# A gate formed one step ahead, reordered and padded products, and a stage's loads moved into the stage in front

## The diff under test

The weights of stage c, two of its chunks, its constant tiles and the folding of the layer norm's scale into `w_in` move into stage b (class `Next`); stage c takes over tiles of stage b (`ahead`) for the mean's weights, the constants, x2 and the padded convolution inputs. In stage c VectorE forms the gate of the next chunk at the end of a step. POOL has one order for all steps. PE forms the mean between two projections, and from chunk 18 on both projections come behind variance and tap sum. The product with 64 columns becomes one with 128 (both halves hold the same weights), and the product over 64 rows one over 128, with zeros in the other half. ACT takes tanh earlier from chunk 18 on.

```diff
+class Next:
+    def __init__(self, nc, ctx, d):
...
+        self.w_x_hi = [sb(f"w_x_hi{g}", [2 * HI, NBC + NDT]) for g in range(2)]
+        self.w_in_hi = sb("w_in_hi", [P, 2, 2 * HI])
...
 # attention_and_mlp, sync
             for s in range(CHUNKS + LATE):
+                if s == 8:
+                    sp.wait_ge(following.cleared, 1)
+                    for dst, src in following.loads:
+                        sp.dma_start(dst[:], src).then_inc(following.w_loaded, DMA)
+                if s == CHUNKS + 1:
+                    sp.wait_ge(x2_ready, CHUNKS)
+                    for p in range(2):
+                        sp.wait_ge(x2_stored[p], DMA)
+                        sp.wait_ge(y_stored[p], DMA)
+                        sp.wait_ge(taps_stored[p], 2 * TAP_DMAS * DMA)
+                    for i in range(2):
+                        load_chunk(sp, d, Chunk(0, 0, i), following.taps, following.y, x1, following.in_loaded)
 # attention_and_mlp, gpsimd: five memsets in its first step (ones, w_x_hi, taps)
 # attention_and_mlp, vector
+            def fold_following():
+                w_in, w_in_hi, bias_in = following.w_in, following.w_in_hi, following.bias_in
+                dve.wait_ge(following.w_loaded, DMA * len(following.loads))
+                dve.wait_ge(following.bias_ready, 1)
+                nc.vector.tensor_copy(bias_in[:, 0:2], next_bias[:, 0:2])
+                nc.vector.tensor_copy(bias_in[0:P, 2:4], next_bias[0:P, 2:4])
+                nc.vector.tensor_scalar(following.b_half[:], following.b_sa[:], 0.5, None, ALU.mult)
+                for h in range(2):
+                    for g in range(2):
+                        last = nc.vector.tensor_scalar(w_in_hi[:, h, HI * g:HI * (g + 1)], w_in[:, h, LO:C],
+                                                       following.ln_gb[:, h, 0:1], None, ALU.mult)
+                last.then_inc(following.w_in_copied, 1)
+                dve.wait_ge(following.w_in_copied, 1)
+                for h in range(2):
+                    last = nc.vector.tensor_scalar(w_in[:, h], w_in[:, h], following.ln_gb[:, h, 0:1], None, ALU.mult)
+                last.then_inc(following.w_folded, 1)
+
             def step(k):
                 ahead, half = k.q // 2 + 1, k.q % 2 * (VTAPS // 2)
+                if k.q == TOTAL + 2:
+                    fold_following()
                 if k.back(5).is_real:
                     copy_taps(k.back(5))
 # attention_and_mlp, tensor: the 20 small products of the bias, at the end of step TOTAL + 1
+                if k.q == TOTAL + 1:
+                    bias_of_following()
 # gate_and_scan_inputs, gpsimd
             def step(k):
                 if k.s == CHUNKS + 2:
                     clear_below()
-                if k.s >= REORDERED and k.back(1).is_real:
-                    sum_squares(k.back(1))
                 if k.is_real:
                     times_gate(k)
-                if k.s < REORDERED and k.back(1).is_real:
+                if k.back(1).is_real:
                     sum_squares(k.back(1))
                 if k.is_real:
                     add_gated(k)
 # gate_and_scan_inputs, vector
+                if k.is_first:
+                    gate_of(k)
                 if now.is_real:
                     center(now)
-                if k.is_real:
-                    gate_of(k)
                 if 0 <= m < LAST:
                     conv(m, half, half + 7)
                 if now.is_real:
                     normalize(now)
                 if 0 <= m < LAST:
                     conv(m, half + 7, half + 9)
+                if k.back(-1).is_real:
+                    gate_of(k.back(-1))
 # gate_and_scan_inputs, scalar, steps from REORDERED on
                     nc.scalar.preload_act_table_set("silu_and_others")
+                    if k.back(-1).is_real:
+                        tanh_of(k.back(-1))
                     if k.s > REORDERED:
...
-                    if k.back(-1).is_real:
-                        tanh_of(k.back(-1))
                     return
 # gate_and_scan_inputs, tensor
-                    lanes, at = ((slice(0, LO), slice(0, LO)), (part(k.q % 2), slice(LO, C)),
-                                 (slice(0, P), slice(2 * P, 3 * P)), (slice(0, P), slice(3 * P, 4 * P)))[t]
+                    lanes, w = ((slice(0, LO), w_in[:, :, 0:LO]), (slice(0, 2 * HI), w_in_hi[:]),
+                                (slice(0, P), w_in[:, :, 2 * P:3 * P]), (slice(0, P), w_in[:, :, 3 * P:4 * P]))[t]
...
-                last = nc.tensor.matmul(xd_ps[0:NBC + NDT, 0:rows * WW], w_x[part(g), 1],
-                                        u_hi[m % 2][part(g), 0:rows].rearrange("p r w -> p (r w)"), start=False, stop=True)
+                last = nc.tensor.matmul(xd_ps[0:NBC + NDT, 0:rows * WW], w_x_hi[g][:],
+                                        u_hi[m % 2][:, 0:rows].rearrange("p r w -> p (r w)"), start=False, stop=True)
...
-                if k.s >= REORDERED and k.back(1).is_real:
-                    variance(k.back(1))
+                first, second = (0, 1), (2, 3)
+                if k.s >= REORDERED:
+                    first, second = (), (0, 1)
                 if k.back(2).is_real:
-                    project(k.back(2), (0, 1))
-                if k.s < REORDERED and k.back(1).is_real:
+                    project(k.back(2), first)
+                if k.back(1).is_real:
                     variance(k.back(1))
                 if k.back(-1).is_real:
                     sum_taps(k.back(-1))
-                if 0 <= k.back(2).s < OWN:
-                    project(k.back(2), (2, 3))
+                projects = k.back(2).is_real and (k.s >= REORDERED or 0 <= k.back(2).s < OWN)
+                if projects:
+                    project(k.back(2), second[0:1])
                 if k.is_real:
                     mean(k)
+                if projects:
+                    project(k.back(2), second[1:2])
                 if k.back(6).is_convolved:
                     x_proj(k.back(6))
```

More of the change, by code:

```diff
@@ L68, in image_loop @@
             end(b)
+DIRS, RANK, STATES = 4, 12, 4
+NDT, NBC = DIRS * RANK, DIRS * 2 * STATES
 LO, HI = 128, 64
@@ L858, in _, with sb, sem, load_chunk @@
             image_loop(pe, step, LATE, start, end)
-def attention_and_mlp(nc, d, ahead):
+class Next:
+    def __init__(self, nc, ctx, d):
+        def sb(name, shape, dt=FP32):
+            return ctx.enter_context(nc.sbuf_tensor("n_" + name, shape, dt))
+        def sem(name):
+            return nc.alloc_semaphore("n_" + name)
+        self.ones = sb("ones", [P, P])
+        self.ln_gb = sb("ln_gb", [P, 2, 2])
+        self.w_in = sb("w_in", [P, 2, 2 * C])
+        self.cw = sb("cw", [LO, 2, 9])
+        self.cb = sb("cb", [LO, 2])
+        self.w_x = sb("w_x", [LO, NBC + NDT])
+        self.w_x_hi = [sb(f"w_x_hi{g}", [2 * HI, NBC + NDT]) for g in range(2)]
+        self.w_in_hi = sb("w_in_hi", [P, 2, 2 * HI])
+        self.b_sa = sb("b_sa", [P, 1])
+        self.b_half = sb("b_half", [P, 1])
+        self.bias_in = sb("bias_in", [LO, 4])
+        self.y = [sb(f"y{p}", [P, 2, NPX]) for p in range(2)]
+        self.taps = [sb(f"taps{p}", [P, NPX]) for p in range(2)]
+        self.cleared = sem("cleared")
+        self.w_loaded = sem("w_loaded")
+        self.in_loaded = [sem(f"in_loaded{p}") for p in range(2)]
+        self.bias_ready = sem("bias_ready")
+        self.w_in_copied = sem("w_in_copied")
+        self.w_folded = sem("w_folded")
+        self.loads = [(self.ln_gb, d["ln3_gb"]), (self.w_in, d["w_in"]), (self.cw, d["cw"]), (self.cb, d["cb"]),
+                      (self.w_x, d["w_x"][:, 0]), (self.b_sa, d["b_sa"])]
+        self.loads += [(self.w_x_hi[g][HI * g:HI * (g + 1)], d["w_x"][HI * g:HI * (g + 1), 1]) for g in range(2)]
+def load_chunk(sp, d, k, taps, y, x2, loaded):
+    px = bass.ds(k.s * NPX, NPX)
+    view = d["planes"][0, PLANE_FROM:PLANE_FROM + 18 * PLANE_STEP].rearrange("(t n) -> t n", t=18)
+    rows = view[:, k.s * ROWS * (WW + 2):(k.s + 1) * ROWS * (WW + 2)]
+    rows = rows.rearrange("t (r c) -> t r c", c=WW + 2)[:, :, 0:WW]
+    x2v, yv = (d[name].rearrange("b (h p) n -> b p h n", h=2) for name in ("x2", "y"))
+    sp.dma_start(taps[k.p][0:18, :].rearrange("t (r w) -> t r w", w=WW), rows).then_inc(loaded[k.p], DMA)
+    sp.dma_start(y[k.p][:], yv[0, :, :, px]).then_inc(loaded[k.p], DMA)
+    sp.dma_start(x2[k.p][:], x2v[0, :, :, px]).then_inc(loaded[k.p], DMA)
+def attention_and_mlp(nc, d, ahead, following):
     with ExitStack() as ctx:
@@ L905, in attention_and_mlp @@
         acc_hi = ps("acc_hi", [2 * HI, ROWS, WW])
+        next_bias = acc_lo[:, 0, 0:4]
         mlp_ps = [ps(f"mlp_ps{i}", [128, NPX]) for i in range(2)]
@@ L1035, in sum_squares, with clear_following @@
                 nc.gpsimd.tensor_tensor(sq_sum[:], sq[:, 0], sq[:, 1], ALU.add).then_inc(sq_summed, 1)
+            def clear_following():
+                nc.gpsimd.memset(following.ones[:], 1.0)
+                for g in range(2):
```

(68 more changed lines are left out.)

## The computation

```python
# end of layer 0
y = gelu(gelu(layernorm(x3) @ w_fc1.T + b_fc1) @ w_fc2.T + b_fc2)
gate = sigmoid(conv2d(y, w_sa, b_sa, padding=1))      # one plane out of 192
x4 = x3 + y * gate
# start of layer 1, x = x4
xn = (x - mean(x)) / sqrt(var(x) + eps) * ln_w + ln_b  # over the 192 channels
xc, z = split(einsum('dc,bchw->bdhw', in_proj_w, xn), 2)
xc = silu(depthwise_conv3x3(xc, conv_w) + conv_b)
x_dbl = einsum('kcd,bkdl->bkcl', x_proj_w, xs)         # xs: xc in 4 scan orders
```

## Baseline

| what | value |
|---|---|
| median time of the kernel | 3038.96 us |
| time of the profiled execution | 3042.07 us |
| span of its slowest core (core 4) | 3040.3 us |
| busy in the span: PE, DVE, ACT, POOL | 2506.5, 2571.1, 2359.8, 2215.8 us |
| last instruction of VectorE in stage b starts | 1097.98 us |
| first centring (L1651) starts, last (32nd) starts | 1126.0, 1531.5 us |
| the three kinds of c step, distance between centrings | 13.5 us (1167.09 to 1180.60), 11.8 and 13.4 in turn (1245.32, 1257.14, 1270.49), 15.2 us (1465.25 to 1480.47) |

### One profiled run, no edit

The page is one execution under the profiler, slowest core; times in us unless marked ns, Lnnn a source line. Parts: engine busy times, 40 slices in busy tenths (PEclk is TensorE's granted clock), DMA queues, the critical chain, the costliest instruction groups (busy, mean ns, idle before and its releaser), DMA issues. The chain is left out here.

```text
span 3040.3 us, 32185 instructions; the slowest of 8 cores (3016.2 to 3040.3 us)
## 1 busy us (share of the span) xinstructions
PE 2506.5 (82%) x7876; PEld 1151.5 (38%) x7876; DVE 2571.1 (85%) x2731; ACT 2359.8 (78%) x3304; POOL 2215.8 (73%) x1536
## 2 busy tenths in 40 slices
PE   6999999699999958988857888776788777777868
PEld 3444444345555522322212222433123444444322
DVE  5889999888888616888877999999899899999968
ACT  3999999467777736877767888888788899999833
POOL 4888998455555535767745676998579999999943
PEclk9999999699999978998768999999899898989979
DMA  4242222044454333654336440002722556563258
GB/s 100 78 122 78 73 78 63 22 106 122 108 129 115 87 76 107 185 166 127 118 98 91 79 60 23 15 14 52 190 62 52 81 89 89 89 87 66 71 132 216
DMA packets 206215, 282.69 MB, mean 93 GB/s; under 512 B 46816, under 2 KB 94784, under 8 KB 203888
## 3 DMA queue, kind: packets, MB, share of 16 engines
q1 hardware_dynamic: 206032, 280.63, 40.1%
HBM read 173.69 MB, written 106.68 MB: 92 GB/s over the span
## 5 line engine op out<-in xcount | busy, mean ns | idle before, releaser
L2310 POOL TENSOR_TENSOR d_hc<-d_h,d_hc 128x512 f32<-128x512 f32 (+2 forms) x384 | 624.8, 1630 | 141.1 <-DVE d_h L2373 106.4
L2373 DVE TENSOR_TENSOR_SCAN d_h<-d_da,d_h,d_b_ps 128x512 f32<-128x512 f32 x495 | 611.2, 1267 | 12.2 <-issue 5.6
L2586 PE MATMUL d_y_ps<-d_hc,d_ident 128*128 128x256 f32 (+1 forms) x1280 | 490.6, 510 | 68.3 <-POOL d_hc L2310 66.4
L2441 ACT ACTIVATE d_da<-d_dt,d_zero,d_a 128x512 f32<-128x512 f32 x512 | 382.3, 804 | 0.4
L393 POOL TENSOR_TENSOR a_qk<-a_qk,a_prod 128x512 f32<-128x512 f32 x264 | 335.3, 1270 | 51.4 <-ACT a_prod L668 32.5
L2355 DVE TENSOR_TENSOR d_b_ps<-d_b_ps,d_du 128x1024 f32<-128x1024 f32 (+1 forms) x272 | 311.8, 1146 | 29.7 <-POOL d_du L2285 17.1
L2586 PEld LDWEIGHTS d_y_ps<-d_hc,d_ident 128*128 128x128 f32 x1280 | 244.0, 205 | 222.6 <-issue 130.1
L792 PE MATMUL a_qkv_ps<-a_x,a_wqkv 96*128 96x512 f32 (+1 forms) x640 | 312.1, 613 | 0.1
L443 DVE SCALAR_TENSOR_TENSOR a_both_acc<-a_raw,a_wdw,a_both_acc 128x512 f32<-128x512 f32 x462 | 309.5, 746 | 0.0
L2452 ACT COPY d_hc<-d_c_ps 128x512 f32<-128x512 f32 (+2 forms) x320 | 239.5, 748 | 81.0 <-PE d_c_ps L2546 79.3
L2285 POOL TENSOR_TENSOR d_du<-d_dt,d_u 128x512 f32<-128x512 f32 x176 | 248.7, 1413 | 59.1 <-ACT d_dt L2431 38.5
(11 more groups left out here) (268 smaller groups left out, 5606.5 us busy)
## 6 DMA issues: line engine op xcount, KB each, us to landing
d_bt<-dts_turned SPq DMA_DIRECT2D x64, 512.0 KB, 7.9
a_x_in<-in_x SPq DMA_DIRECT2D x32, 384.0 KB, 3.9
x<-a_x SPq DMA_DIRECT2D x32, 384.0 KB, 3.0
v<-a_v_raw SPq DMA_DIRECT2D x32, 384.0 KB, 4.4
h_x<-x SPq DMA_DIRECT2D x32, 384.0 KB, 4.6
x<-b_x SPq DMA_DIRECT2D x32, 384.0 KB, 3.2
y<-b_y SPq DMA_DIRECT2D x32, 384.0 KB
c_y<-y SPq DMA_DIRECT2D x32, 384.0 KB
```

Of the source, the lines that this page charges most:

```text
L2310: nc.gpsimd.tensor_tensor(c, states, c, ALU.mult).then_inc(hc_ready, 1)
L2373: nc.vector.tensor_tensor_scan(x.run(h[x.p][:, n]), x.run(da_of(x, n)), x.run(bt_of(x)[:, n - x.by_dve] if by_pool else b_ps[:, n]), initi ...
L2441: nc.scalar.activation(da_of(x, n), dt[x.n % DT_DEPTH][:], ACT.Exp, scale=a[:, x.tile, o:o + 1], bias=zero[:, 0:1]).then_inc(da_ready, 1)
L2586: last = nc.tensor.matmul(out, ident[:], hc_of(x)[:, state], start=(state == 0 and not (x.o and x.columns)), stop=(state == STATES - 1))
```

## Measured

The edit saved 1.1% of the run time.

The changed kernel takes 0.9885 of the time before (95% interval 0.9841 to 0.9928), which of 3038.96 us is some 35 us; its runs took 3008.27, 3012.22 and 3014.04 us, and the profiled one is that of 3012.22 us. The medians, 3038.96 and 3012.22 us, lie 26.7 us apart. A fourth run, at 3136.03 us, had one die at a clock of 0.86 instead of 0.93 over the whole program; such runs are left out of every ratio here, for all kernels. The spans of the eight cores have a mean of 3000.1 us, 31.6 less than the 3031.7 before.

What follows compares the result with a forecast made beforehand. Stage c was taken as bound by VectorE with TensorE close behind, VectorE standing still where the clock is lower. Start 10, waits for the mean 27 and padding 4 sum to 41 us, so 2998 us, 8 in 10 between 2980 and 3016.

Steps and rivals of the forecast that it cites:

- The start, 10 us: Start of stage c: first tap sum, 11.5 us after the first instruction, runs at once; less 1.5 us for stage b's tail, net 10.
- What bounds the stage: Stage c: VectorE bounds, TensorE close behind; at lower clock VectorE waits 51.4 us for the mean, 36.3 for the deviation.
- The waits for the mean, 27 us: Stage c's steps: gate out of the loop and mean one projection earlier give back about 27 of 51.4 us of VectorE waits.
- The mean one projection earlier: TensorE's order in stage c: with the gate's move, expected to bring about 27 us of the waits for the mean back.
- Padding, 4 us: Stage c's products: fewer matmul shape switches, and GpSimd freed earlier by the gate, give 4 of 36.3 us of deviation waits.
- The way to the other side: Gate at step's end: VectorE waits 1.8 us for tanh in 31 steps, 56 us, ending at 3054; held unlikely, slower 0.03.

## Afterwards

### Why the prediction was right, and where it was right by luck

Of the 31.5 us gained between the last tap copy and stage d, the early loads bring 11.6, and the main cause of the rest is the padding of two TensorE products, which keeps TensorE's granted clock up in the second half of stage c. With early loads and padding alone, every order left as it was, that part took 452.3 us, against 486.4 with the early loads alone, 498.0 before and 466.5 with the whole change; the stretch between the 18th and the 32nd centring took 163.2 us at a clock of 0.92, against 191.4 at 0.75. The new orders are worth 7.8 us without the padding (478.6) and cost 14.2 us on top of it. So the whole change gives 31.5 us there, where its loads and padding alone give 45.7. With only the mean's old place given back to the whole change, the part takes 452.3 us too: the 14.2 us are the price of the mean's new place. The other new orders then come out about even, with 10.8 us won between the first and the seventh centring and 11.4 lost between the 18th and the 32nd.

- **The total.** 2998 us was forecast within 2980 to 3016, 41 us of gain; the runs took 3008.27 to 3014.04 us, at a ratio of 0.9885, and the cores' spans fell by 31.6 us on the mean. The range held by luck in part: the terms for waits and padding, 31 us together against some 20 measured, had their shares the wrong way round, one too large and one too small.
- **The start, 10 us.** It was read from the 11.5 us between the stage's first instruction and its first tap sum, less an estimate for stage b's tail. Measured 9.8 us, and with the loads moved alone 9.8 us again (and 1.8 us in the steps behind it). This step held; stage b's tail showed no cost at all.
- **What bounds the stage.** The forecast had VectorE as the bound with TensorE close behind, but in its own row TensorE is busy 47.71 of 50 us and VectorE 44.97. It also put all of two waits down to the low clock: of the 51.4 us for the mean 8.35 lie ahead of the first centring and so belong to the start, and of the 36.3 us for the deviation 13.2 lie in the stretch at a clock of 1.00.
- **The waits for the mean, 27 us, by the gate out of the loop and the mean one projection earlier.** The waits did go (51.4 to 6.3 us), and the two stretches where they stood became 10.3 and 16.9 us shorter, which is 27.2. But that this fits the 27 is luck: padding and the early loads have their part in the number, and the step missed what made the waits of the late stretch. They were a symptom of steps in which TensorE ran near 1.2 GHz (clock 0.54): the four projection products took 6.56 us there and 3.74 at 2.4 GHz. With early loads alone VectorE waited 33.4 us for the mean in the late stretch; with padding added, the gate and the mean where they had been, 5.4 us, and the stretch took 163.2 us. The whole change leaves it at 173.7. Without padding the orders brought it from 191.4 to 175.6 us and the clock from 0.75 to 0.85, so there they mend the same steps as the padding, and less well. In the early stretch the step was sound: padding alone left 21.7 us of waits for the mean and 77.3 us, the whole change 5.6 and 70.6. All told, the orders alone brought 20.5 us in these two stretches and lost 11.8 between them.
- **The mean one projection earlier, taken as a gain everywhere.** It gained 0.9 us in the late stretch and lost 4.1 in the early one. At full clock, too, it is a loss: 146.2 us instead of 138.4 for eleven steps, and 136.2 once the mean alone was put back behind both projections. The forecast missed that the mean's product writes the PSUM tile which the normalization still reads, so that TensorE stands still (25.0 us in 22 waits) with two projections behind it, and the next square behind those.
- **Padding, 4 us.** This is the term that was mis-sized: added to the early loads it is worth 34.1 us (486.4 less 452.3), added to the loads and the new orders 12.1 us (478.6 less 466.5). It was priced by the gaps it spares at full clock, and those are indeed small: 2.1 us in the eleven steps at full clock with the old orders, 4.0 with the new ones. Its value is in the clock. That this is so was shown from the other side: two filler products a step, unused by anything behind them, with no padding and no gap spared, held the clock at 0.96 and brought the same stretch to 163.5 us.
- **The way to the other side, VectorE waiting 1.8 us for tanh in every step.** It did not come: 12.7 us in 5 waits, one of 7.6 for the stage's first gate. The margin was thinner than said: in the full-clock steps of the kernel before tanh ended 1.1 to 1.2 us ahead of the next centring, not 2.

The forecast's profile had the clue: the stretch at 0.73 had long steps and the one at 1.00 none. It took the low clock as a condition of the place and not as something that the change could move. The Trainium skill, "TensorE: Matmul & The Clock Gate", section "What's actually happening", says that the engine's default state is the throttled one and that activity releases it. The run with the filler products agrees: more work on TensorE, and a clock of 0.96 instead of 0.75.

What stays open: by which property the padded products hold the clock, the fuller array or the changes of shape that are spared between products. In a full-clock step with padding TensorE is busy 8.29 of 11.44 us and in one without 8.67 of 11.01, and the clock held with padding all the same. The filler shows only that the clock was the cost and that added work can hold it. Nor was it isolated which piece of the new orders makes the late stretch 10.5 us longer than padding alone does; the mean's place is not it, since the stretch took 174.6 us with the mean put back. For the early stretch either the gate's or the mean's new place is enough with padding: 66.5 us with the mean put back, 69.4 with the gate put back, 77.3 with both.

### What to carry to other kernels

When the long steps of a stage coincide with a lower granted clock, ask first what would hold the clock. Here more or fuller work for TensorE gave more in the stretch with the low clock (27.9 and 28.2 us) than a new order of the same work (15.8 us), and it takes a few lines to try. A change of several parts should be taken apart from both ends: padding removed from the whole looked like 12 us, added to the early loads it was 34, since it and the reordering repair the same steps. Before a product is moved ahead in an in-order engine, look at who still reads the tile that it writes; everything queued behind it waits too.

### What the runs showed of the hardware that was not expected

- Two extra products in each step (1.53 us at full clock) made a stretch of fourteen steps 27.9 us shorter, by lifting its granted clock from 0.75 to 0.96.
- A product with 64 columns or over 64 rows has a gap at its borders that padding to 128 removes. The timeline of weight loads in the kernel with early loads alone (core 6) shows the load after such a switch coming 0.76 to 0.80 us after the last one, and between like loads 0.24 to 0.29 us after it:

```profile
1247.48 0.21 PEld L1912 LDWEIGHTS c_xd_ps<-c_u_hi,n_w_x_hi 64*80 64x80 f32 x2 [0.80 <-issue]
...
1248.49 0.30 PEld L1883 LDWEIGHTS c_xz_ps<-c_xg,n_w_in 96*128 96x128 f32 x2 [0.80 <-issue]
```

With padding alone the same two places (core 4):

```profile
1249.37 0.15 PEld L1912 LDWEIGHTS c_xd_ps<-c_u_hi,n_w_x_hi 128*80 128x80 f32 x1 [0.28 <-issue]
...
1250.23 0.19 PEld L1883 LDWEIGHTS c_xz_ps<-c_xg,n_w_in 96*128 96x128 f32 x1 [0.28 <-issue]
```

The Trainium skill, "TensorEngine Tiling (Array Packing)", section "Key Properties", says that a change of tiling mode drains the engine. These rows agree, and give the size here: a pair of records still takes 1.02 to 1.08 us, and the next pair starts about 0.1 us later (0.95 to 1.02 us from pair to pair instead of 0.86).
